# A two-layer attention and expert kernel: heads of 32 contracted rows, four side by side, with a constant softmax shift

### What is the reference?

```python
# x: (1, 2048, 128), 16 heads of 8, float32
Q = rope(split_heads(x @ q_proj_weight.T)); K = rope(split_heads(x @ k_proj_weight.T))
V = split_heads(x @ v_proj_weight.T)
scores = where(causal, Q @ K.T / sqrt(8), -inf)            # first attention: causal over 2048
x = layernorm(x + (softmax(scores) @ V) @ o_proj_weight.T)
# second block, on 4 x 128 tokens in its setup, here on 2048
h = layernorm(x, ln1_w, ln1_b)
q, k, v = heads(h @ w_qkv)
y = x + (softmax(q @ k.T / sqrt(8)) @ v) @ w_proj          # second attention: all 2048 keys
z = layernorm(y, ln2_w, ln2_b)
e = argmax(z @ gate_w + gate_b)                            # one of 8 experts for each token
y = y + gelu(z @ w1[e]) @ w2[e]
out = layernorm(x + y)
```

### Which lines change?

A head has 32 contracted rows (no shift row) and four heads stand at partitions 0, 32, 64 and 96. The shift is a constant: 0 in the first attention, 58 in the second, given as the bias of the exponential. Whether it is safe is computed (an upper bound from norms, and a lower bound of each row's maximum over 32 keys, before 64), and where it isn't, a general path recomputes the block as a loop; its flag is read once per attention. The scratch holds both copies of each part, so that rows come in four transfers; each part is written twice. All four blocks' parts have places of their own, and the second attention has its own values tile. The second attention follows the first without a stop: its first block's groups 0 and 1 take the 12 older key tiles first, then the last four, and half sums are added; the last block's preparation is side work of that block. In the causal groups the four diagonal key tiles come first. The expert stage lies in the parts. TensorE projects the keys before the queries.

```diff
-ROWS = NP * NP * DK
-KR = ROWS + 1
-NSUB = 64
+NSUB = 32
+SHIFT = {1: 0.0, 2: 58.0}
...
+            if a == 2 and qb == 0:
+                spans = [(0, 0, OLD), (1, 0, OLD), (0, OLD, T), (1, OLD, T), (2, 0, T), (3, 0, T)]
...
+        def run_step(r, n):
+            causal, kt = r["a"] == 1, r["k0"] + n
+            if causal:
+                kt = (r["qb"] * TB + n) % r["k1"]
+            cut = causal and kt >= r["qb"] * TB
+            done = sum(TB for q in RUNS[:r["n"]] if q["a"] == 1)
+            return dict(r=r, t=r["t0"] + n, kt=kt, lo=(kt % TB) * P if cut else 0,
+                        cut=2 * (done + kt % TB) + 1 if cut else None, start=n == 0, stop=n == r["k1"] - r["k0"] - 1)
...
-            def to_scratch(a, p3, scratch, b):
-                sp.dma_start(scratch[a - 1, :, :, :, b * BLK:(b + 1) * BLK].rearrange("j d h t -> (d h) j t"),
-                             p3[:, b % 2]).then_inc(A[a]["parts_out"][b % 2], 16)
+            def keys_out(a, b):
+                sp.wait_ge(A[a]["k_split"], b + 1)
+                for i in range(NP):
+                    sp.dma_start(k_scratch[a - 1, i, :, :, :, b * BLK:(b + 1) * BLK].rearrange("j d h t -> (d h) j t"),
+                                 k3[:, b]).then_inc(k_out[b], 16)
+            def rows_in(rows, scratch, a, g0, g1, t0, t1, done):
+                src = scratch[a - 1].rearrange("i j d (g f) t -> f (i j d) g t", f=HG)
+                for f in range(HG):
+                    sp.dma_start(rows[f * ROWS:(f + 1) * ROWS], src[f, :, g0:g1, t0:t1]).then_inc(done, 16)
...
+            for qb in range(1, NB):
+                scored(1, qb - 1)
+                if qb + 1 < NB:
+                    query_rows(1, qb + 1)
+                else:
+                    query_rows(2, 0)
+                keys_out(2, qb - 1)
+                queries_out(2, qb - 1)
+            sp.wait_ge(gen_passed, NB)
+            for g, r in enumerate(runs_in(1, NB - 1)):
+                sp.wait_ge(S_set, 2 * (r["t0"] + S // P))
+                rows_in(kaf[:, g:g + 1, 0:OLD * P], k_scratch, 2, g, g + 1, 0, OLD * P, k_early[g])
+            query_rows(2, 1)
+            keys_out(2, NB - 1)
+            sp.wait_ge(k_out[NB - 1], 64)
+            rows_in(kaf[:, :, OLD * P:S], k_scratch, 2, 0, G, OLD * P, S, k_late)
...
-            def scores(s, slot, g, kt_at, t, lo, p):
-                    rows = slice(hh * HALF, hh * HALF + KR)
-                    pair = g * HG // 2 + p
-                    last = mm(score_banks(t, p)[:, hh, lo:BLK], KAv[rows, pair, kt_at:kt_at + P], QAv[rows, slot, pair, lo:BLK])
+            def scores(step):
+                        rows = slice((2 * p + hh) * ROWS, (2 * p + hh + 1) * ROWS)
+                        last = mm(score_banks(t, p)[:, hh, step["lo"]:BLK],
+                                  KAv[rows, r["g"], step["kt"] * P:(step["kt"] + 1) * P],
+                                  QAv[rows, r["qb"] % 2, r["g"], step["lo"]:BLK])
...
-                                         ACT.Exp, scale=SCALE).then_inc(s["exp"], 1)
+                                         ACT.Exp, bias=-SHIFT[r["a"]], scale=SCALE).then_inc(exp, 1)
...
+            def evac(r):
+                dve.wait_ge(pv, 2 * (LEAD + r["t0"] + r["k1"] - r["k0"]))
+                if r["opens"] and r["closes"]:
+                    ins = copy(accs[:, :], sums)
+                elif r["closes"]:
+                    ins = tt(accs[:, :], sums, half[:, r["g"], :], ALU.add)
+                else:
+                    ins = copy(half[:, r["g"], :], sums)
+                ins.then_inc(evac_done, 1)
```

### What did one profiled run look like?

The page is one execution under the profiler, slowest core; times in us unless marked ns, Lnnn a source line. Parts: engine busy times, 40 slices in busy tenths (PEclk is TensorE's granted clock), DMA queues, the critical chain, the costliest instruction groups (busy, mean ns, idle before and its releaser), DMA issues.

```text
span 1062.8 us, 24412 instructions
## 1 busy us (share of the span) xinstructions
PE 905.1 (85%) x9808; PEld 400.9 (38%) x9822; DVE 361.5 (34%) x1022; ACT 800.5 (75%) x908; POOL 232.3 (22%) x361
## 2 busy tenths in 40 slices
PE   4586999999998954999999999999999999995261
PEld 2243444334443422343344444433444434443031
DVE  6551453421432043410014333143332433334662
ACT  7165788789898923999999998968889889982240
POOL 6341212111110111000003233222232132331243
PEclk9767999899999976999999999968999879996575
DMA  8795012010035126800020000300000010000101
GB/s 246 143 135 120 2 42 42 1 41 3 2 73 68 31 30 106 174 6 2 3 41 27 2 2 3 66 11 26 2 3 17 12 36 2 1 12 16 35 1 35
DMA packets 30258, 43.03 MB, mean 40 GB/s; under 512 B 3904, under 2 KB 14656, under 8 KB 30144
## 3 DMA queue, kind: packets, MB, share of 16 engines
q1 hardware_dynamic: 28576, 37.75, 18.0%
q0 software_dynamic: 1536, 3.67, 1.2%
q10 hardware_dynamic: 32, 0.03, 0.0%
HBM read 28.73 MB, written 12.45 MB: 39 GB/s over the span
## 4 chain that ended last, share of the span: by engine, by line
PE 70%; DVE 9%; DMA 7%; ACT 6%; issue 4%; SPq 2%; POOL 1%; POOLq 0%; ACTq 0%; DVEq 0%
PE ps L437 66%; DMA k_scratch<-parts 4%; ACT probs L862 4%; PE ps L442 3%; PE ps L694 2%; ACT key_rows L899 1%; DMA query_rows<-neg_shift_final 1%; SPq L329 1%; ACT squares_blockdiag L876 1%; SPq L321 1%; DVE ln_stats L1079 1%; DVE ln_newton L1072 1%; DVE ln_newton L1073 1%; DVE ln_newton L1074 1%; DVE squares_blockdiag L1371 1%
## 5 line engine op out<-in xcount | busy, mean ns | idle before, releaser
L862 ACT ACTIVATE probs<-ps 128x1024 f32<-128x1024 f32 (+3 forms) x832 | 746.1, 1002 | 128.8 <-PE ps L437 126.0
L437 PE MATMUL ps<-probs,values 128*9 128x256 f32 (+1 forms) x6528 | 446.6, 388 | 1.9 <-DVE q_rotated L1227 0.8
L437 PE MATMUL ps<-query_rows,key_rows 33*128 33x512 f32 (+3 forms) x1664 | 336.9, 469 | 30.6 <-DMA query_rows<-neg_shift_final 13.3
L437 PEld LDWEIGHTS ps<-probs,values 128*9 128x9 f32 x6528 | 145.9, 91 | 225.4 <-issue 127.0
L437 PEld LDWEIGHTS ps<-query_rows,key_rows 33*128 33x128 f32 x1664 | 142.7, 193 | 215.6 <-ACT probs L862 116.3
L972 POOL TENSOR_SCALAR_AFFINE_SELECT probs<-probs 128x256 f32<-128x256 f32 x128 | 53.5, 418 | 268.9 <-ACT probs L862 266.8
L1005 POOL COPY expert_stage<-early_late 128x512 f32 x72 | 46.0, 677 | 161.9 <-PE ps L437 161.9
L1227 DVE COPY q_rotated<-ps 128x512 f32<-128x512 f32 x32 | 22.1, 690 | 161.6 <-PE ps L437 161.5
L986 POOL DMA_INDIRECT z_sorted<-z_rows,row_shift x16 | 15.8, 990 | 237.5 <-issue 168.6
L1001 POOL COPY expert_stage<-parts 128x512 f32 x72 | 47.9, 709 | 54.0 <-PE ps L437 48.6
L937 ACT ACTIVATE expert_stage<-parts 128x512 f32 x24 | 15.1, 630 | 48.8 <-DVE row_shift L1366 27.5
(11 more groups left out here) (168 smaller groups left out, 625.7 us busy)
## 6 DMA issues: line engine op xcount, KB each, us to landing
query_rows<-q_scratch SPq DMA_DIRECT2D x64, 128.0 KB
key_rows<-k_scratch SPq DMA_DIRECT2D x20, 256.0 KB, 7.7
q_scratch<-parts SPq DMA_DIRECT2D x8, 512.0 KB, 3.4
k_scratch<-parts SPq DMA_DIRECT2D x8, 512.0 KB, 3.7
key_rows<-k_scratch SPq DMA_DIRECT2D x16, 192.0 KB, 6.5
parts<-in_w SPq DMA_DIRECT2D x1, 2048.0 KB, 18.1
early_late<-in_w SPq DMA_DIRECT2D x8, 256.0 KB, 5.8
early_late<-z_sorted SPq DMA_DIRECT2D x4, 384.0 KB, 3.0
```

The lines of the kernel that those rows point to most:

```text
L437: return nc.tensor.matmul(out, l, r, start=start, stop=stop, skip_group_check=True)
L862: nc.scalar.activation(Pr[:, i % 2, 2 * p:2 * p + 2, lo:BLK], score_banks(t, p)[:, :, lo:BLK], ACT.Exp, scale=SCALE).then_inc(s["exp"], 1)
```

### How fast was the old version?

| | |
|---|---|
| median of 3 runs | 1054.88 us (1051.29 to 1055.4) |
| profiled execution, its own time | 1064.6 us |
| its span | 1062.8 us |
| PE busy | 905.1 us (85%) |
| ACT busy | 800.5 us (75%) |
| DVE busy | 361.5 us (34%) |
| POOL busy | 232.3 us (22%) |
| DMA | 43.03 MB, 39 GB/s HBM traffic over the span |

### Did it help?

The kernel now needs 7.4% less time.

The median went from 1054.7 to 977.46 us (four runs each; 972.09 to 978.66 after), a ratio of 0.9264 with a 95% interval of 0.9224 to 0.9304: 77 us less, where 115 had been forecast. The profiled run before took 1064.6 us, 10 us above its median, so differences between the two traces add up to 86 us rather than 77.

What follows compares the result with a forecast made beforehand. TensorE and ScalarE were taken to share the bound, with ScalarE bounding both attentions afterwards. Savings of 38 (expert blocks), 25 (first attention), 32 (between attentions) and 20 us (start) made 1054.9 - 115 = 940 us, range 905 to 985.

Steps and rivals of the forecast that it cites:

- this hole: Between the attentions: early queries and older keys, and the last preparation under running steps, were to give -32 us.
- The feared wait for late keys: Second attention: its keys come so late that the gap between the attentions stays; part of the slower case of about 1075 us.
- The step that failed: Expert work, 600 to 980 us: faster score products leave ScalarE as bound, about 342 us, giving -38 us.
- its 3% and some waits: Expert work, 600 to 980 us: ScalarE's 314 us of work plus 3% idling and some waits make about 342 us.
- The tail: End of the kernel: 80 us that were to stay as they were.
- up to 0.4 us of each step: Where TensorE is behind, all four score products streaming together give back up to 0.4 us of its 1.9 per step.
- The first attention: From 100 to 380 us, where TensorE was said to lead too: -25 us, shorter blocks before included.
- The start: Chain waits 22.0 us for one scratch write; shift row, settling and ones rows go, scratch writes double: -20 us.
- The rival: Whole kernel: row groups don't overlap, doubled writes cost 30 us, late keys keep the gap: about 1075 us; slower: chance 0.03.

### Why was the prediction right in its direction and too hopeful in its size?

- **The main cause.** The largest part of the gain is that the second attention now starts without a stop. Between the two attentions ScalarE, which takes the exponentials, had almost no work for about 40 us, and the forecast took 32 us for this hole. With only the last block's preparation taken out from under the running steps again, the kernel took 1021.75 us instead of 977.46: 44 of the 77 us gained. In the traces the hole and the block behind it took 160.0 us before and 121.5 after (38.5 less), with 118.4 us of ScalarE's work. The feared wait for late keys is absent: from 70 to 876 us TensorE waits for no transfer.
- **The step that failed: the three query blocks with expert work, -38 us forecast, -10 measured.** Two things were wrong in it. First, the forecast read the stretch from 600 to 980 us, but the last exponential starts at about 961.5, and 18.5 us of that stretch are tail. From 600 to 961.5 us ScalarE had 312.8 us of work in 361.5, so its own rule (ScalarE's work, its 3% and some waits, 342 us) gives about -20 there, not -38. The tail, put at 80 us, took 101.3 before and 100.9 after. Second, it said that four score products cost TensorE 0.86 us, that TensorE (94% busy) was therefore behind in those blocks, and that four heads side by side give back up to 0.4 us of each step. The 0.86 us was read in a stretch where ScalarE set the pace. Where TensorE really is behind at the full clock (2.4 GHz), four products took 0.66 us before and take 0.44 now. A step cost it 0.66 + 0.98 us, less than ScalarE's 1.83 even before. In the first of these blocks 64 steps at 0.22 us took 14 us of work from TensorE, and the block took 134.0 us before (mean granted clock 1.00) and 136.0 after (0.97): at the full clock TensorE's throughput didn't set the time.
- **Where it did set the time.** In 44.3 us of these blocks before, at a granted clock of 0.50 (1.2 GHz), TensorE was busy throughout: there four products took 1.15 us and sixteen value instructions about 1.8, together more than ScalarE's 1.83, and ScalarE stood idle for 17.0 us. After, such stretches came to 20.4 us, with 5.1 us of idle time. This difference of 12 us is more than the 10 that the blocks gained. It is read from one trace each, and the one before ran 10 us above its median. The forecast had no term for the clock.
- **Busy time as a sign.** The Trainium skill says in Perfetto Trace Analysis (opening note) that "matmul busy time (the `TensorMatrix` row) is a bad metric, because matmuls are pipelined". The trace agrees that it misleads: TensorE shows 120.36 us busy in 121.5 in a block where ScalarE sets the pace, and 127 to 131 busy in 136 to 140 where more work was added.
- **What costs in those blocks at the full clock.** A burst of side work on TensorE outlasts what ScalarE has queued, and ScalarE pauses: 0.56 us behind a piece of expert work before, 0.34 now, which is the 0.22 us that four side by side save once. It then sets the pace again, so a faster TensorE has nothing more to give. With at most two heads streaming together the kernel took 990.19 us: 13 us is the worth of four side by side in the whole kernel, where 64 steps in each of the three blocks at 0.22 us would alone come to 42. Most of the 13, 6.5 to 9.5 us, lies in one block whose mean granted clock was 0.93. With three quarters of each down product (the second product of the experts) left out, 11.7 us of TensorE's work, the kernel took 968.06 us and the three blocks gave 5 to 10 us; that fits pauses behind bursts and a bound by throughput alike. The case against the throughput rests on the 13 us in place of 42, and on the block of 134.0 and 136.0 us. The Trainium skill (TensorE: Matmul & The Clock Gate, section Measured speedup vs the span model) gives 3.07 times for four tiles of 32 rows; here no run has one tile alone, and from two groups to four the ratio is 0.66 to 0.44, that is 1.5.
- **The first attention: -25 us forecast, -22.5 measured, for other reasons.** The forecast gave it to the faster products as well, and that the two sizes agree is luck. With two heads wide its blocks were 27.5, 69.5, 88.0 and 117.0 us, 3.5 us more in all. The place of the diagonal gave nothing (974.78 us with it last). What the traces show gone is the wait of 7.9 us for the second block's shift row, and a pause of 3.2 us of TensorE in the fourth block for which the trace names no other engine. The mean granted clock of the four blocks was 0.76, 0.91, 0.95 and 0.97 before and 0.88, 0.90, 1.00 and 1.00 after. How the rest divides, and what that pause was, stays open.
- **The start: -20 us forecast, -14.5 measured, by another mechanism.** It was read from a scratch write of 22.0 us in the chain. But that write starts at 61.74 us, after the first exponential (57.50), and stands on the way to the second block's rows. A transfer in the shift row's place, with TensorE waiting for it, changed nothing (977.08 us), and writing each part once in place of twice, at the price of more transfers, gave 980.3, within the uncertainty. The traces show the settling of the first shift gone from TensorE's order, where the third block's projection moved from 34.19 to 22.30 us: 11.9 of the 14.5 us. No run put the settling back, so this is read and not shown by experiment.
- **The rival** (no overlap of row groups, 30 us for the doubled writes, late keys) came true in none of its three parts: four products fell from 0.66 to 0.44 us, the first exponential came 14.5 us earlier, and no late keys were waited for. Its time of 1075 us isn't what its parts add up to either; 1054.9 and 30 are 1085.
- **The range, 905 to 985 us,** held 977 near its upper end. The whole gain was overstated by 38 us by the medians (29 between the two traces), of which the expert blocks alone are 28; that the hole gave 6.5 us more than forecast in the traces made up for the 5.5 missing at the start.

### What carries over to other kernels?

Before a faster engine is credited with its saved time, look for a place where it is behind and read its price there: back-to-back issue in a stretch paced by another engine shows that engine's pace. With a short queue between two engines (three pairs of score banks in this kernel), side work costs its excess over the queue at each burst, so the number and length of the bursts count, not only the sum of busy time. Busy times of two groups that run at the same time must not be added: that made about 2.1 us of one down product that took 0.98. Before a stretch is summed, check where the stage in it ends. A hole in which the bounding engine has no work was the surest term here: forecast at 32 us, it gave 38.5 in the traces, and 44 when it was put back.

### What did the runs show of the hardware?

- At the full clock four fp32r products of 32 contracted rows and 512 columns took 0.44 us in four row groups and 0.66 in two; at half the clock 0.73 and 1.15. In two groups 33 rows (the kernel before) and 32 (the run two heads wide) took the same 0.66 and 1.15.
- The overlap of row groups shows only when the products are issued together: in the stretch paced by ScalarE, the timeline has the same 0.92 us for four of them before and after.
- Writing 8.4 MB less, at the price of twice as many transfers for the keys and four times as many for the queries, moved the time by 3 us, within the uncertainty.
- In the two-wide run and in the kernel before, a block with a lower mean granted clock (0.93 and 0.91) was also the longest (146.0 and 146.5 us); with four side by side the expert blocks stayed at 0.96 to 0.99 in five traces. Whether the faster products keep the clock up, or only cost less when it falls, isn't settled.
